# Two loads of 86 partitions, each issued as one of 80 partitions and one of 6

## The edit

`EVEN` is `86 // 16 * 16 = 80`. The source and the destination of each of the two B loads stay the same; each is issued in two parts, partitions 0 to 79 and 80 to 85. Each part adds 16 to the load's semaphore, so its readers wait for 32. `B_down` isn't changed.

```diff
 BQ = F // RANK
+EVEN = BQ // 16 * 16
@@ SyncE, after the loads of block 5
                 for m, b in enumerate((self.B_gate, self.B_up)):
-                    sp.dma_start(self.stage_b[m][:], b[0, window].rearrange("a (q i) r -> q a i r", i=RANK))\
-                        .then_inc(sem(f"b_in{m}"), 16)
+                    rows = b[0, window].rearrange("a (q i) r -> q a i r", i=RANK)
+                    for part in (slice(0, EVEN), slice(EVEN, BQ)):
+                        sp.dma_start(self.stage_b[m][part], rows[part]).then_inc(sem(f"b_in{m}"), 16)
                 sp.dma_start(self.stage_bd[:], self.B_down[0, window].rearrange("a (p i) r -> p a i r", i=HQ))\
                     .then_inc(sem("b_in2"), 16)
@@ put_in_order
-        eng.wait_ge(sem(f"b_in{n}"), 16)
+        eng.wait_ge(sem(f"b_in{n}"), 32 if n < 2 else 16)
```

## The program it belongs to

```python
# layer 1: causal convolution along L = 512, one kernel for each of H = 32 channels
dtA = A * dt[:, None]
K = 2.0 * einsum('hn,hnl->hl', C * (exp(dtA) - 1) / A, exp(dtA[:, :, None] * arange(L))).real
y = irfft(rfft(u * mask, 2 * L) * rfft(K, 2 * L))[..., :L] + u * mask * D[:, None]
x = x + y * mask
# layer 2: gated feed-forward; every batch row has the adapter of its index
gate = x @ W_gate.T + 0.5 * (x @ A_gate[idx].T) @ B_gate[idx].T     # B_gate: (1, 16, 1376, 16)
up   = x @ W_up.T   + 0.5 * (x @ A_up[idx].T)   @ B_up[idx].T
act  = silu(gate) * up
x = x + act @ W_down.T + 0.5 * (act @ A_down[idx].T) @ B_down[idx].T
```

## Where the time went without the edit

| | us |
|---|---|
| median of 3 runs | 1097.81 (1095.65 to 1098.67) |
| span of the profiled execution | 1094.5 |
| TensorE busy | 1037.3 (95%) |
| VectorE busy | 539.3 (49%) |
| ScalarE busy | 417.3 (38%) |
| GpSimd busy | 67.6 (6%) |
| DMA queue of the loads | 10.3% of 16 engines' span |
| A_gate and A_up loads (80 partitions, 160 KB each), issue to landing | 3.9 |
| B_down load (128 partitions, 160 KB), issue to landing | 16.9 |

### One profiled run, no edit

One profiled execution on the slowest core, in us unless ns is written; L12 is line 12 of the kernel. 1 busy time (PEld: TensorE's weight loads), 2 busy tenths in 40 slices (PEclk: granted clock), 3 DMA queues, 4 the chain that ended last, 5 costly groups with the idle time before them and its releaser, 6 DMA issues.

```text
span 1094.5 us, 12971 instructions
## 1 busy us (share of the span) xinstructions
PE 1037.3 (95%) x4843; PEld 857.0 (78%) x4843; DVE 539.3 (49%) x725; ACT 417.3 (38%) x638; POOL 67.6 (6%) x62
## 2 busy tenths in 40 slices
PE   3187999999999999999999999999999999999998
PEld 3176788878888788878888788878888788878886
DVE  6557444374444644364444644454544735354332
ACT  4364533253334533253333543253323533244321
POOL 3420000000000000001000000000000100000000
PEclk9688999999999999999999999999999999999999
DMA  5451000020100200011100201002000201000000
GB/s 179 127 157 39 1 20 20 1 73 4 38 0 0 77 19 19 0 38 38 38 0 0 77 8 30 0 0 77 27 11 0 77 0 38 0 0 39 1 1 38
DMA packets 23133, 35.94 MB, mean 33 GB/s; under 512 B 4007, under 2 KB 10979, under 8 KB 22083
## 3 DMA queue, kind: packets, MB, share of 16 engines
q1 hardware_dynamic: 23106, 35.62, 10.3%
HBM read 27.14 MB, written 8.47 MB: 33 GB/s over the span
## 4 chain that ended last, share of the span: by engine, by line
PE 92%; DMA 2%; DVE 2%; SPq 2%; issue 1%; ACT 0%; DVEq 0%; ACTq 0%
PE ring L1240 17%; PE ring L1241 17%; PE ring L1242 17%; PE ring L1309 7%; PE down L1240 7%; PE down L1241 7%; PE down L1242 7%; PE td L1241 2%; PE td L1242 2%; PE td L1240 2%; DMA stage<-in_L_cond_W_gate 2%; PE ring L1270 1%; PE down L1364 1%; PE ring L1257 1%; PE down L1207 1%; SPq L424 1%
## 5 line engine op out<-in xcount | busy, mean ns | idle before, releaser
L1240 PE MATMUL ring<-xT_hi,wgs_hi 128*128 128x512 f32 x704 | 278.4, 395 | 0.6 <-DVE silu L1080 0.6
L1241 PE MATMUL ring<-xT_lo,wgs_hi 128*128 128x512 f32 x704 | 274.6, 390 | 0.0
L1242 PE MATMUL ring<-xT_hi,wgs_lo 128*128 128x512 f32 x704 | 274.1, 389 | 0.0
L1080 DVE TENSOR_TENSOR silu<-silu,ring 128x512 f32<-128x512 f32 (+1 forms) x88 | 60.4, 687 | 260.4 <-PE ring L1309 258.8
L1240 PEld LDWEIGHTS ring<-xT_hi,wgs_hi 128*128 128x128 f32 x704 | 132.6, 188 | 30.2 <-issue 2.0
L671 ACT CAST act_hi<-silu 128x512 fp32r<-128x512 f32 (+1 forms) x88 | 54.6, 621 | 264.8 <-DVE silu L1080 264.8
L1242 PEld LDWEIGHTS ring<-xT_hi,wgs_lo 128*128 128x128 f32 x704 | 132.2, 188 | 28.1
L1241 PEld LDWEIGHTS ring<-xT_lo,wgs_hi 128*128 128x128 f32 x704 | 132.3, 188 | 26.4
L1240 PE MATMUL down<-wds_hi,act_hi 128*128 128x512 f32 (+1 forms) x352 | 138.5, 394 | 0.0
L1241 PE MATMUL down<-wds_lo,act_hi 128*128 128x512 f32 (+1 forms) x352 | 137.3, 390 | 0.0
L1242 PE MATMUL down<-wds_hi,act_lo 128*128 128x512 f32 (+1 forms) x352 | 137.2, 390 | 0.0
(11 more groups left out here) (186 smaller groups left out, 1175.0 us busy)
## 6 DMA issues: line engine op xcount, KB each, us to landing
toep<-kernel_rows SPq DMA_DIRECT2D x32, 256.0 KB, 3.5
x_in<-in_x SPq DMA_DIRECT2D x28, 256.0 KB, 3.0
out_x<-resid SPq DMA_DIRECT2D x7, 1024.0 KB, 4.5
stage<-in_L_cond_W_gate SPq DMA_DIRECT2D x10, 256.0 KB, 3.5
stage<-in_L_cond_W_up SPq DMA_DIRECT2D x10, 256.0 KB, 3.7
stage<-in_L_cond_W_down SPq DMA_DIRECT2D x10, 256.0 KB, 4.1
resid<-in_x SPq DMA_DIRECT2D x1, 1024.0 KB, 7.2
out_x<-resid SPq DMA_DIRECT2D x4, 256.0 KB, 2.2
```

What stands on the lines that cost most here:

```text
L1080: dve.tensor_tensor(silu, silu, self.bank(t, ("u", fc))[0:rows, 0:tok], ALU.mult)\
L1240: pe.matmul(out, lh, rh, start=start, stop=False)
L1241: pe.matmul(out, lh, rl, start=False, stop=False)
L1242: return pe.matmul(out, ll, rh, start=False, stop=stop)
```

## Measured

The kernel now needs 1.1% less time.

| | before | after |
|---|---|---|
| median, us | 1098.14 (1095.65 to 1098.67) | 1083.85 (1083.38 to 1087.8) |
| span of the profiled execution, us | 1094.5 | 1081.9 |
| TensorE busy, us | 1037.3 (95%) | 1038.2 (96%) |

The ratio is 0.9885, with a 95% interval of 0.987 to 0.99: the changed kernel is faster by 1.0 to 1.3%, 11.0 to 14.3 us. The spans of the two profiled executions differ by 12.6 us. TensorE's busy time is 0.9 us longer; what went away is idle time, 57.2 us before and 43.7 us after.

The account below looks back on a forecast made before the run. The prediction took one DMA queue, then TensorE, as deciding where the change acts, with VectorE the next bound: 1097.8 - 13.1 + 1 (clock) = 1085.7 us, range 1082.5 to 1090.5.

Parts of the forecast that it names:

- The main cause: B loads: about 2 of 16 DMA engines carry both 430 KB loads at 46 GB/s; 80 partitions should use all 16.
- The step from there to the time: SyncE's queue: block 6's weights, behind the B and B_down loads, issue near 33 us instead of 47.39 us.
- The cap: TensorE's kernel sums can't start before VectorE's last input at 45.08 us, so 13.1 us reach the end.
- The landing of block 6: Behind some 2.6 MB at 300 GB/s, block 6's weights land near 40 us; its 13 transposes end before 44 us.
- The term for the clock: TensorE's sums and the transposes after them may run partly at granted clock 0.50, giving back some 1 us.
- What follows moves as a block: Whatever hangs on the kernel sums or on loads behind them should move together after the 13.1 us gain.

## Review

### Why the prediction was right

The prediction was 1085.7 us in a range of 1082.5 to 1090.5; measured were 1083.85 us.

**The main cause: two loads of 86 partitions were carried by two of the 16 DMA engines, and with 80 and 6 partitions they no longer are.** In the kernel before, the DMA share was 0.14 at 46 GB/s for the length of these loads; after the change it is 1.07 at 252 GB/s. Split into parts of 43 and 43 partitions, the loads had a share of 0.07 at 23 GB/s and the kernel took 1115.16 us; split into 70 and 16 it took 1084.75 us. So neither the number of loads nor their size made the difference, and a multiple of 16 isn't needed either: the largest divisor of the partition count that is at most 16 fits all of it. The packets of the B loads in the traces say the same: with 43 partitions 1 was under way for 36 of 40 us, with 86 it was 2 for 16 of 20 us, with 70 most often 14 or 15, with 80 most often 16 or 17. The Trainium skill, page "DMA: Bandwidth & Descriptors", section "Why a DMA increments its semaphore by 16 and not by 1", states this rule: a DMA issued from SyncE runs on the largest k of at most 16 that divides, in both access patterns, the size of the slowest dimension that isn't 1. The traces agree for 43 (a share of 0.07, one engine) and 86 (0.14, two engines).

**The step from there to the time was right in its result; its account of the wait was incomplete.** The prediction put block 6's lateness down to its late issue. SyncE's issues of `B_up` and `B_down` were blocked for 7.03 and 9.50 us, and block 6 of the weights stood behind them in the same queue. After the change they take 0.74 us (two issues) and 0.52 us, and TensorE's idle time ahead of block 6 fell from 19.57 to 5.00 us. With the whole loads of 86 partitions moved behind block 7 the first kernel sum also started early, at 44.42 us, but TensorE then stood 11.21 us for block 8, and the time was 1097.78 us, as before. Order alone gained nothing: the stall follows whatever stands behind the slow loads. But the late issue isn't the whole wait. In the kernel before, 224 of the 256 packets of 2 KB in block 6's `W_gate` and `W_up`, 14 in 16, had started by 51.9 us; no further packet of that size started until 53.4 us, when the B loads were nearly through (53.66 us), and the transposes followed at 55.42 us. With 43 and 43 partitions it was 240 packets, 15 in 16, before such a gap. So block 6's own share on the slow engines waited behind the B loads. How much an earlier issue alone would have gained was not tested.

**The cap was right.** Block 6 was issued 15.2 us earlier, where 14 to 15 us were forecast; of this the prediction let 13.1 us through, because the sums also need VectorE's last factor, done at 45.08 us in the kernel before. After the change the sum was released by VectorE, done at 44.36 us: 0.7 us earlier than before, so the sum came 13.8 us earlier and not 13.1. This isn't the change's doing: the ScalarE table load ahead of this chain already started 0.7 us earlier (28.46 against 29.18 us), before the first B load was issued (29.81 us). With the two B loads left out altogether (their staging tiles filled with a constant), block 6 was transposed 4.9 us sooner, and the kernel still took 1084.31 us: no further gain from these loads was measured.

**The landing of block 6 was about right.** Forecast were an arrival near 40 us and transposes done before 44 us; they ran from 41.06 to 44.02 us. The forecast took 300 GB/s for the bytes ahead of it; from 30 to 41 us it was 244. There was 0.3 us to spare.

**The term for the clock was a little large, and another small one was missing.** 1 us was given back for sums and transposes at the lower level of TensorE's clock. The first 8 matmuls of the sums took 2.07 us instead of 1.48 us, after a wait in which the granted clock was 0.50 (1.2 GHz); the next 8 took 1.09 instead of 1.06 us, so this cost 0.6 us. "What follows moves as a block" missed 0.6 to 0.7 us more: the transposes after the sums moved by 13.2 us, the first convolution product by only 12.5 us. Between them TensorE waited 0.46 us for a `W_down` piece that had not held it up before. The wait isn't there in the run without the B loads; why that piece landed later was not tested.

**The size.** The forecast gain was 13.1 - 1 = 12.1 us. In the traces it is 13.1 + 0.7 (VectorE earlier) - 0.6 (clock) - 0.7 (`W_down`) = 12.5 us at the first convolution product, and 12.6 us at the end. That the 0.7 us of VectorE and the 0.7 us of `W_down`, neither of them forecast, cancel is luck. The medians differ by 14.3 us, and the interval of the ratio spans 11.0 to 14.3 us, so the forecast lies inside it. A timed run is 1.8 us longer than its span, so the profiled execution of the kernel before stands at about 1096.3 us, 1.8 us under the median of 1098.14 us, and that of the kernel after at its median; this is why the traces show 1.7 us less than the medians.

### What to carry to other kernels

When the DMA share stands still at about one or two sixteenths (0.07 and 0.14 here) while a large load is in flight, look at the partition count of that load: 43 and 86 left 15 and 14 engines idle, and a split whose larger part has a count with a divisor near 16 (80 gives 16, 70 gives 14) put it right, here for two further issues of about 0.4 us each. Then look at what stands behind the load in its queue, since that is where the time is lost (by the late issue, and by the share that this next load has on the slow engines), and at what else the stalled engine needs, since that is where the gain ends. Here, moving the loads later without curing them only moved the stall.

### What the runs showed that was not expected

- Two loads of 430 KB on two engines held the block issued behind them for 25 us from the first B issue (25.1 us ahead of block 6, 24.8 us with the loads moved ahead of block 8), though 860 KB (880,640 bytes) at 46 GB/s are only 19.1 us. The excess of 6 us is most of why the run with the loads moved came out at 1097.78 us and not at the 1091 to 1095 us expected of it. The packets show where it goes. In the kernel before, the first packet of the B loads starts 2.8 us after their first issue (33.17 us), the packets take until 53.66 us, 20.5 us, and TensorE starts on block 6 1.8 us later. With the loads moved the three parts are 1.7, 21.9 and 1.2 us. In both runs the last sixteenths of the following block's packets come only when the B loads are nearly through: 224 of 256 start, then none for 1.5 us (from 51.91 and from 56.14 us).
- With one engine instead of two, the blocked issues grew from 16.5 us (7.03 + 9.50) to 35.9 us (7.24 + 19.13 + 9.49), more than double, while the issue behind the last B load took 9.5 us in both.
- A few us of idle time in the preparation went straight into the span, though TensorE was busy for 95% of it before: the average hid a stretch in which it did nothing for 19.57 us.
- Single executions differ by TensorE's clock after the same pause. The first nine products with the A weights took 3.9 us in both profiled executions of the pair (from 99.56 us before and from 86.96 us after), at a granted clock of 0.58 over 4.5 us; with the split at 70 and 16 (from 89.36 us) and without the B loads (from 87.70 us) they took 2.2 us at 1.00. TensorE had stood 1.40 us ahead of them in all four; in the 5 us up to their start the granted clock was 0.50 in the pair and 0.67 and 0.64 in the other two. What tips it is not shown. These 1.7 us are why the execution with 70 and 16 ended only 0.8 us after that with 80 and 6, though its first sum started 1.9 us later, and why that without the B loads ended 1.1 us before it, though its first sum started 1.2 us later. That both executions of the pair had the low level is luck, and it let the gain be read from them directly.
